# A four-layer graph network on one core: new lags and engine orders in the passes over edges

### What is the reference?

```python
edge_index = jnp.stack([src, dst])
x = _layernorm(x + _L0(x, edge_index, ...))          # attention, score = exp(clip(K[src]*Q[dst]))
x = _layernorm(x + _L1(x, edge_index, edge_attr_64)) # (x[src] + mlp(edge_attr)) * edge_weight, summed by dst
x = _layernorm(x + _L2(x, edge_attr_3, edge_weight)) # equivariant messages from xs[src], xv[src]
x = _layernorm(x + _L3(x, src, dst))                 # a = f_src[src] + f_dst[dst]; softmax by dst and feature

# L0
dot = jnp.sum(K[src] * Q[dst], axis=-1, keepdims=True) / np.sqrt(D)
score = jnp.exp(jnp.clip(dot, -5.0, 5.0))
wV = segment_sum(V[src] * score, dst); Z = segment_sum(score, dst)
# L3
e = jnp.where(a >= 0, a, 0.2 * a)
ex = jnp.exp(e - segment_max(e, dst)[dst])
rst = segment_sum(f_v[src] * ex / segment_sum(ex, dst)[dst], dst)
```

### Which lines change?

The stage lists of the four gathering passes get new lags and a new order. In edges0 the 0/1 matrix `sel_t` gets five buffers instead of two, and the sums of a group are issued in two halves around the queries. In edges1 two of the four loads of edge attributes per group are issued by ACT instead of SP, and `select` moves one step back. In edges2 the ring `h2` grows from two to five. In edges3_max the stages behind the gather move one step back, with a new order; its `sel_t` keeps two buffers. edges3 and the gather itself keep their code.

```diff
-        def scatter(self, g, parts):
-            for i in range(GROUP):
+        def scatter(self, g, parts, items=range(GROUP)):
+            for i in items:
...
-        def __init__(self, ps, s_used):
+        def __init__(self, ps, s_used, places=2):
...
-            self.sel_t = ps.sb("sel_t", [P, 2, GROUP, P])
+            self.sel_t = ps.sb("sel_t", [P, places, GROUP, P])
...
         def turn(self, g):
             self.here(V, g)
-            if g.old(2):
-                V.wait_ge(self.s_used, g.upto(-2))
+            if g.old(self.places):
+                V.wait_ge(self.s_used, g.upto(-self.places))
...
     def edges0():
-            by_node = ByNode(ps, s_q)
+            by_node = ByNode(ps, s_q, SPAN)
...
-            def sums(g):
+            def sums_a(g):
                 PE.wait_ge(s_msg, g.upto(0))
                 PE.wait_ge(ps.s_sel, g.upto(0))
-                ps.scatter(g, lambda i: [(0, msg[:, g.at(SPAN), i, :])])
-
-            ps.run([(0, gather), (2, queries_to_edges), (5, sums), (6, ps.add(0)), (4, message),
-                    (6, ps.add(1)), (3, products), (6, ps.add(2)), (3, dot), (6, ps.add(3)), (3, score),
-                    (1, by_node.turn), (3, distance), (3, at_zero)])
+                ps.scatter(g, lambda i: [(0, msg[:, g.at(SPAN), i, :])], (0, 1))
+
+            def sums_b(g):
+                ps.scatter(g, lambda i: [(0, msg[:, g.at(SPAN), i, :])], (2, 3))
+
+            ps.run([(0, gather), (6, sums_a), (3, queries_to_edges), (6, sums_b), (3, distance), (3, at_zero),
+                    (1, by_node.turn), (6, ps.add(0)), (4, message), (6, ps.add(1)), (3, products), (6, ps.add(2)),
+                    (3, dot), (6, ps.add(3)), (3, score)])
...
     def edges1():
             def gather(g):
                 ps.gather(g, ps.s_sums[-1])
+                attributes(g, SP, SP_ENGINE, (0, 1))
+
+            def attributes(g, engine, kind, items):
                 u = g.at(SPAN)
...
                 if g.old(SPAN):
-                    SP.wait_ge(s_h, g.upto(-SPAN))
-                for i in range(GROUP):
-                    SP.dma_start(attr[0:ED, u, i, :], a["attr_rows"][ds(chunks[i], 1), :, :]
-                                 .rearrange("a k e -> (a k) e")).then_inc(s_attr[u], 16)
+                    engine.wait_ge(s_h, g.upto(-SPAN))
+                for i, chunk in zip(items, chunks):
+                    engine.dma_start(attr[0:ED, u, i, :], a["attr_rows"][ds(chunk, 1), :, :]
+                                     .rearrange("a k e -> (a k) e")).then_inc(s_attr[u], 16)
+
+            def attributes_by_act(g):
+                attributes(g, A, ACT_ENGINE, (2, 3))
...
-            ps.run([(0, gather), (1, hidden), (3, sums), (2, weighted), (4, ps.add(0)), (4, ps.add(1)),
-                    (4, ps.add(2)), (4, ps.add(3)), (0, ps.select)])
+            ps.run([(0, gather), (1, hidden), (3, sums), (2, weighted), (0, attributes_by_act), (1, ps.select),
+                    (3, ps.add(0)), (3, ps.add(1)), (3, ps.add(2)), (3, ps.add(3))])
...
     def edges2():
-            h2 = ps.sb("h2", [RH + 1, 2, 4 * P])
+            h2 = ps.sb("h2", [RH + 1, SPAN, 4 * P])
...
-                if g.old(2):
-                    A.wait_ge(s_w, g.upto(-2))
+                if g.old(SPAN):
+                    A.wait_ge(s_w, g.upto(-SPAN))
...
             ps.run([(0, gather), (1, hidden1), (3, hidden2), (5, weights), (7, sums),
-                    (2, silu1), (4, silu2), (5, distance), (5, at_zero), (6, by_direction), (6, by_scalars), (6, dot),
-                    (8, ps.add(0)), (6, m1), (8, ps.add(1)), (6, m2), (8, ps.add(2)), (6, m3), (8, ps.add(3))])
+                    (6, distance), (6, at_zero), (2, silu1), (4, silu2),
+                    (6, by_direction), (6, dot), (6, by_scalars), (6, m1), (6, m2), (6, m3),
+                    (8, ps.add(0)), (8, ps.add(1)), (8, ps.add(2)), (8, ps.add(3))])
...
     def edges3_max():
-            ps.run([(0, gather), (4, keep), (2, both_ends), (4, forward), (6, backward), (8, sums),
-                    (3, take), (7, only_last), (6, distance), (6, at_zero), (5, scan), (9, ps.add(0)), (9, ps.add(1)),
-                    (9, ps.add(2)), (9, ps.add(3)), (4, resets), (3, leaky), (1, by_node.turn)],
+            ps.run([(0, gather), (5, keep), (10, sums), (3, both_ends), (5, forward), (7, backward),
+                    (9, only_last), (4, take), (8, distance), (8, at_zero),
+                    (4, leaky), (6, scan), (10, ps.add(0)), (5, resets), (10, ps.add(1)), (10, ps.add(2)),
+                    (10, ps.add(3)), (1, by_node.turn)],
                    [(s, N_GROUPS // ROUND * 16) for s in s_kept])
```

More of the change, by code:

```diff
@@ L51 @@
 PE_ENGINE = mybir.EngineType.PE
+ACT_ENGINE = mybir.EngineType.Activation
 SP_ENGINE = mybir.EngineType.SP
@@ L916, in build @@
     class ByNode:
-        def __init__(self, ps, s_used):
-            self.ps, self.s_used = ps, s_used
+        def __init__(self, ps, s_used, places=2):
+            self.ps, self.s_used, self.places = ps, s_used, places
             self.near = ps.sb("near", [P, SPAN, GROUP, P + 1])
-            self.sel_t = ps.sb("sel_t", [P, 2, GROUP, P])
+            self.sel_t = ps.sb("sel_t", [P, places, GROUP, P])
             self.s_near = [ps.sem(f"near{u}") for u in range(SPAN)]
@@ L938, in turn @@
             self.here(V, g)
-            if g.old(2):
-                V.wait_ge(self.s_used, g.upto(-2))
-            V.tensor_scalar(self.sel_t[:, g.r2], self.near[:, g.at(SPAN), :, 1:], node_step[:], None, ALU.is_equal
+            if g.old(self.places):
+                V.wait_ge(self.s_used, g.upto(-self.places))
+            V.tensor_scalar(self.sel_t[:, g.at(self.places)], self.near[:, g.at(SPAN), :, 1:], node_step[:], None, ALU.is_equal
                             ).then_inc(self.s_t, 1)
@@ L973, in queries_to_edges @@
                 for i in range(GROUP):
-                    m = PE.matmul(bank[B_Q[g.r2]][:, i * P:(i + 1) * P], by_node.sel_t[:, g.r2, i, :],
+                    m = PE.matmul(bank[B_Q[g.r2]][:, i * P:(i + 1) * P], by_node.sel_t[:, g.at(by_node.places), i, :],
                                   side(ds(tiles[i], 1)).rearrange("p a d -> p (a d)"),
@@ L1040, in gather @@
                 ps.gather(g, ps.s_sums[-1])
+                attributes(g, SP, SP_ENGINE, (0, 1))
+            def attributes(g, engine, kind, items):
                 u = g.at(SPAN)
                 _, chunks = nc.values_load_multi_w_load_instructions(
-                    chunk_of[0:1, ds(g.n * GROUP, GROUP)], engines=(SP_ENGINE,), min_val=0, max_val=N_CHUNKS - 1,
-                    skip_runtime_bounds_check_because=CLIPPED)
+                    chunk_of[0:1, ds(g.n * GROUP + items[0], len(items))], engines=(kind,), min_val=0,
+                    max_val=N_CHUNKS - 1, skip_runtime_bounds_check_because=CLIPPED)
                 if g.old(SPAN):
-                    SP.wait_ge(s_h, g.upto(-SPAN))
-                for i in range(GROUP):
-                    SP.dma_start(attr[0:ED, u, i, :], a["attr_rows"][ds(chunks[i], 1), :, :]
-                                 .rearrange("a k e -> (a k) e")).then_inc(s_attr[u], 16)
+                    engine.wait_ge(s_h, g.upto(-SPAN))
[4 more added lines that the diff above has]
+                attributes(g, A, ACT_ENGINE, (2, 3))
             def hidden(g):
@@ L1151, in silu2 @@
                 A.wait_ge(s_h2, g.upto(0))
-                if g.old(2):
-                    A.wait_ge(s_w, g.upto(-2))
+                if g.old(SPAN):
+                    A.wait_ge(s_w, g.upto(-SPAN))
                 for h in range(2):
                     units = slice(h * RH, (h + 1) * RH)
-                    m = A.activation(h2[0:RH, g.r2, h * 2 * P:(h + 1) * 2 * P], hidden_bank(g, 1)[units, :], ACT.Silu,
+                    m = A.activation(h2[0:RH, g.at(SPAN), h * 2 * P:(h + 1) * 2 * P], hidden_bank(g, 1)[units, :], ACT.Silu,
                                      bias=b1[units, :])
@@ L1164, in weights @@
                 for i in range(GROUP):
-                    m = PE.matmul(bank[B_W[g.r2]][:, i * P:(i + 1) * P], h2[:, g.r2, i * P:(i + 1) * P], w2[:],
+                    m = PE.matmul(bank[B_W[g.r2]][:, i * P:(i + 1) * P], h2[:, g.at(SPAN), i * P:(i + 1) * P], w2[:],
                                   start=True, stop=True)
@@ L1267, in both_ends @@
                     PE.matmul(to, ident[:], ps.row(g)[:, i, 0:D], start=True, stop=False)
-                    m = PE.matmul(to, by_node.sel_t[:, g.r2, i, :],
+                    m = PE.matmul(to, by_node.sel_t[:, g.at(by_node.places), i, :],
                                   side(ds(tiles[i], 1)).rearrange("p a d -> p (a d)"),
@@ L1367, in to_edges @@
                 for i in range(GROUP):
-                    m = PE.matmul(bank[B_M[g.r2]][:, i * P:(i + 1) * P], by_node.sel_t[:, g.r2, i, :],
+                    m = PE.matmul(bank[B_M[g.r2]][:, i * P:(i + 1) * P], by_node.sel_t[:, g.at(by_node.places), i, :],
```

### What does the profiler show before the change?

One profiled execution on the slowest core, in us unless ns is written; L12 is line 12 of the kernel. 1 busy time (PEld: TensorE's weight loads), 2 busy tenths in 40 slices (PEclk: granted clock), 3 DMA queues, 4 the chain that ended last, 5 costly groups with the idle time before them and its releaser, 6 DMA issues. The chain is left out here.

```text
span 6068.2 us, 110546 instructions
## 1 busy us (share of the span) xinstructions
PE 4044.7 (67%) x23105; PEld 3469.5 (57%) x23106; DVE 3944.7 (65%) x9753; ACT 3028.4 (50%) x7943; POOL 3807.4 (63%) x3836
## 2 busy tenths in 40 slices
PE   1544444433666666655888888866878888699993
PEld 1444444433555555544666666646777777677772
DVE  5666666665444444344777777736777777688887
ACT  1344444432222222234666666625777777678884
POOL 1577777755777777614777777607777777444443
PEclk9778877776777777766998888988999999899996
DMA  3544444432333333201111111117777777677772
GB/s 91 162 155 153 151 152 154 155 108 66 78 78 78 78 77 78 64 13 50 55 55 55 55 55 55 47 38 236 261 259 261 260 262 259 203 249 250 250 250 84
DMA packets 451724, 824.76 MB, mean 136 GB/s; under 512 B 121836, under 2 KB 223618, under 8 KB 451364
## 3 DMA queue, kind: packets, MB, share of 16 engines
q1 hardware_dynamic: 304872, 469.72, 23.2%
q0 software_dynamic: 141696, 349.47, 19.7%
q10 hardware_dynamic: 5052, 4.43, 0.3%
HBM read 677.74 MB, written 143.81 MB: 135 GB/s over the span
## 5 line engine op out<-in xcount | busy, mean ns | idle before, releaser
L896 DVE TENSOR_TENSOR acc<-acc,banks 128x256 f32 (+2 forms) x4400 | 1610.4, 366 | 922.6 <-PE banks L875 521.4
L875 PE MATMUL banks<-e_msg,e_sel 128*128 128x256 f32 (+1 forms) x5280 | 1184.2, 372 | 11.3 <-DVE e_msg L1217 4.7
L875 PEld LDWEIGHTS banks<-e_msg,e_sel 128*128 128x128 f32 x5280 | 948.0, 210 | 98.4 <-DVE e_msg L1217 5.5
L813 POOL DMA_INDIRECT e_rows<-kv_t,e_index x800 | 784.9, 981 | 243.9 <-issue 239.9
L813 POOL DMA_INDIRECT e_rows<-x_t,e_index x800 | 777.6, 972 | 243.8 <-issue 242.6
L813 POOL DMA_INDIRECT e_rows<-up_t,e_index x800 | 776.6, 971 | 243.8 <-issue 238.0
L813 POOL DMA_INDIRECT e3m_rows<-fsv_t,e3m_index x800 | 767.4, 959 | 244.0 <-issue 240.0
L849 ACT ACTIVATE e_away<-node_iota,local 128x128 f32<-128x128 f32 x2640 | 844.1, 391 | 6.2
L974 PE MATMUL banks<-acc,e_sel_t 128*128 x1760 | 311.8, 332 | 583.1 <-DVE e_sel_t L941 582.4
L1065 ACT ACTIVATE e_rows<-banks,e_rows 128x128 f32<-128x128 f32 x880 | 252.5, 371 | 883.6 <-PE banks L1056 401.1
L1056 PE MATMUL banks<-e_w,e_attr 65*128 65x128 f32 x1760 | 286.3, 315 | 519.3 <-DMA e_attr<-in_attr_rows 393.3
(11 more groups left out here) (197 smaller groups left out, 7861.6 us busy)
## 6 DMA issues: line engine op xcount, KB each, us to landing
e_near<-near_d SPq DMA_DIRECT2D x440, 258.0 KB, 5.4
edge_rows<-e3m_rows SPq DMA_DIRECT2D x220, 512.0 KB, 5.6
e_rows<-edge_rows SPq DMA_DIRECT2D x220, 512.0 KB
e3m_near<-near_d SPq DMA_DIRECT2D x220, 258.0 KB, 4.9
e_attr<-in_attr_rows SPq DMA_DIRECT2D x880, 32.0 KB
e_rows<-kv_t,e_index POOLq DMA_INDIRECT x800
e_rows<-x_t,e_index POOLq DMA_INDIRECT x800
e_rows<-up_t,e_index POOLq DMA_INDIRECT x800
```

Of the source, the lines that this page charges most:

```text
L813: G.indirect_dma_start(out=self.rows[:, u, i, 0:self.width], out_offset=None, in_=self.table, in_offset=bass.IndirectOffsetOnAxis(ap=index ...
L875: m = PE.matmul(bank[n_bank][:, col + at:col + at + rows.shape[1]], self.place_of_sel(g)[:, i, :], rows, start=True, stop=True)
L896: V.tensor_tensor(to, to, bank[n_bank][:, col:col + self.sums].unsqueeze(1), ALU.add).then_inc(self.s_added[i], 1)
```

### How fast was the old version?

| what | value |
|---|---|
| time before, median of 3 runs | 6,073.89 us (6,066.23 to 6,078.58) |
| profiled execution, its own time | 6,069.96 us |
| its span | 6,068.2 us |
| busy PE / DVE / POOL / ACT | 4,044.7 (67%) / 3,944.7 (65%) / 3,807.4 (63%) / 3,028.4 us (50%) |
| weight loads of PE (PEld), beside the matmuls | 3,469.5 us (57%) |
| mean granted clock of PE, full speed = 1 | 0.838 |
| DMA | 824.76 MB, 136 GB/s over the span |

### What did the forecast say?

The prediction took POOL's issue of gathers to bound the four gathering passes. Its sum was 6,074 - 4,490 + 4,490 with some -2 us, giving 6,072 us, range 6,045 to 6,094.

### What happened to the run time?

New time over old: 1.0066, so slower.

The changed kernel takes 6,110.77 us (median of 8 runs, 6,106.95 to 6,118.14), against 6,071.82 us for the kernel before on the same chip. The ratio is 1.0066 (95% interval 1.0055 to 1.0077): slower by 0.7%, or 39 us. The profiled execution of the changed kernel took 6,100.66 us, with a span of 6,098.9 us, 30.7 us more than the span of before.

The account below looks back on a forecast made before the run.

Parts of the forecast that it names:

- what bounds the passes: Four gathering passes: POOL's issue of 3,520 gathers, 1.26 to 1.29 us apiece, about 4,490 us, 74% of the span, sets the time.
- the loosened chains through PE: Four gathering passes: waits the change removes lie off the path; PE and DVE idle time moves elsewhere, POOL's pace stays.
- the near ring holding the maximum pass back: edges3_max: ring freed one step later by resets, step misses POOL's 5.06 us; 0.3 us over 220 steps, about 6,140 us; slower 0.16.
- the step that took the gathers' own time as unchanged: Four gathering passes: gather, its ring of ten and table are untouched, so 4,490 us goes out and 4,490 us comes back.
- the few gathers that last 1.1 to 1.4 us: Gathering passes: DVE's new order may shift these few long gathers, worth ten us either way.
- the drains: Pass ends after the last gather: attribute pass one step less, maximum pass one more, about 2 to 5 us each, opposite signs.

Follow-up runs that it names:

- e3m_run: Not a run: a buffer of edges3_max, written by DVE's scan (L1312 before, L1323 after) from e3m_reset, itself and banks.
- e3m_reset: Not a run: a buffer of edges3_max that the scan reads; resets fills its tile by subtracting two slices of near.
- e3m_sel_t: Not a run: the buffer `sel_t` of edges3_max, written by turn (L941 before, L942 after) from e3m_near and node_step.
- e3m_near: Not a run: the near buffer of edges3_max, loaded by DMA from near_d and read by turn.

### Why was the prediction wrong?

The prediction was 6,072 us, range 6,045 to 6,094, most likely no change; the kernel took 6,111 us, 0.7% more than before.

**The main cause** of the slowdown, worth about half of the 39 us, is DVE's new order in the pass edges3_max. POOL issues 880 gathers in that pass, one after another, and sets its time. A gather that starts while DVE runs resets (a subtraction of two SBUF tiles) or turn (the tensor_scalar that makes `sel_t`) is held, and ends 0.82 us after that instruction's end; a free one takes 0.95 us. The new order put resets and turn onto the starts of gathers: they stretched 38 gathers by 10.0 us in the trace before and 192 by 32.6 us after, and the gathers of the pass took 1,137.6 us instead of 1,116.6 us. With DVE's old order put back in this pass alone, lags and all other edits kept, the kernel took 6,088 us, ratio 1.0036 instead of 1.0066; with the new stage list of this pass as the only edit of the kernel before, it took 6,087 us against 6,068 us. With resets and turn replaced by reductions of one SBUF tile in the same place (resets 0.69 us either way, turn 0.68 us instead of 0.51; the kernel then leaves out the segment resets and the destination term of this layer), no gather in the loop lasted over 0.96 us and the changed kernel took 6,077 us.

**Right: what bounds the passes.** The prediction said that POOL's issue of gathers bounds the four gathering passes, and that the loosened chains through PE lie off the path. That held: POOL's waits for semaphores in edges0 and edges3_max are the same 5.2 and 4.3 us, and the idle time before a gather stayed at 305 ns. The rival that it named, the near ring holding the maximum pass back, did not come about: it would have shown as a wait of POOL. The near loads do come later for DVE, which waits 56.8 us for them in 300 us of the changed kernel, but POOL does not see that.

**Wrong: the step that took the gathers' own time as unchanged.** The prediction's sum takes 4,490 us of gathers out and puts 4,490 us back, because the gather's code is untouched; DVE's new order, it said, "may shift the few gathers that last 1.1 to 1.4 us, ten us either way". The long gathers were seen and priced as noise. They were neither few nor noise: before, 420 of the 3,520 gathers of the four passes were stretched, by some 87 us in all without the one of 4.7 us, and 395 of them met a DVE instruction with two SBUF inputs, or turn, at their start. Their number depends on the order of DVE's list, which is what the change rewrites. The term was worth +21.0 us in edges3_max alone, +24.8 us over the four passes in the profiled executions, not zero within ten.

That the old order paid so little of this cost was luck, not design. In it, turn began 1.20 us after resets, with leaky between them, and gathers start 1.25 us apart. So where resets fell just behind the start of a gather, turn did too. In the new order three adds lie between the two, and 1.66 us or more; then one of them tends to be running when a gather starts. In the traces, 87 of the 220 resets and 86 of the 220 turns of this pass began within 0.05 us of a gather's start before, where almost all cost nothing, and 9 and 20 after. The timing of DVE's waits moved as well: before, DVE stopped at the scan, for PE (34.6 us in 300 us), and after, at turn, for the near rows, as the rows of DVE over 4,460 to 4,760 us show (busy us, mean ns, idle before and its end; the kernel before first). That the order raised the count is shown by the run with the order put back. How the starts moved is read from the traces; which of these waits put them there was not tested.

```profile
L1312 DVE TENSOR_TENSOR_SCAN e3m_run<-e3m_reset,e3m_run,banks 128x512 f32<-128x512 f32 x59 | 74.9, 1269 | 34.6 <-PE banks L1321 34.6
...
L941 DVE TENSOR_SCALAR e3m_sel_t<-e3m_near,node_step 128x512 f32<-128x512 f32 x59 | 32.0, 542 | 3.5 <-DMA e3m_near<-near_d 3.3
```

```profile
L1323 DVE TENSOR_TENSOR_SCAN e3m_run<-e3m_reset,e3m_run,banks 128x512 f32<-128x512 f32 x60 | 76.1, 1269 | 0.3 <-PE banks L1332 0.2
...
L942 DVE TENSOR_SCALAR e3m_sel_t<-e3m_near,node_step 128x512 f32<-128x512 f32 x60 | 30.8, 513 | 57.4 <-DMA e3m_near<-near_d 56.8
```

**Wrong: the drains.** The prediction looked at the number of steps: one less for edges1, one more for edges3_max, 2 to 5 us each. In fact edges1's drain, the time from the last gather to the last add, rose by 1.0 us and edges3_max's fell by 3.8 us, so both signs were wrong, while edges2's, which the sum left out, rose by 6.8 us. There the adds were gathered at the end of DVE's list, where each waits for the last one, and a step of DVE grew from 3.86 to 4.84 us. With the list of edges2 put back alone the kernel took 6,098 us, 13 us less than the changed one.

**What stays open.** Put back one at a time, the lists of edges3_max and edges2 give back 17 and 13 us by their ratios, some 30 of the 39 us; the remaining 9 us lie within the uncertainty of these ratios (7 to 9 us each) or in edges0 and edges1, which were not undone separately. A second way to share out the loss agrees: with the one-input reductions in both kernels, so that edges3_max has no stretched gathers in either, they still differ by 0.30% (1.0011 and 0.9981 of the kernel before), 18 us; the other 0.36%, 22 us, goes with the stretching in edges3_max. The kernel with all lists put back together was not run.

### What carries over to other kernels?

Where POOL sets the pace by issuing indirect DMAs, look at the spread of one DMA's duration, not only its mean and its waits: a tail above a steady floor (here 0.95 us, with a tail up to 1.46 us) is lost time on the path, and another engine's instructions may be its cause. Before reordering an engine that is "off the path", ask which of its instructions can hold the one that is on it; here a tensor_tensor with two SBUF inputs on DVE cost up to 0.5 us of POOL, one with an input from PSUM cost none, and a tensor_scalar over one SBUF tile (turn) cost up to 0.26 us. A longer step that the bound engine hides during a pass is paid in the drain behind it.

### What did the runs show of the hardware that was not expected?

- With the two instructions replaced in edges3_max, each of the 800 gathers of 128 rows in its loop took 0.942 to 0.958 us on POOL, in both kernels, with the DMA engines busy 0.79 of the time. Where a DVE instruction of the two kinds was running at a gather's start, in any pass, the gather ended 0.82 us after it (898 of 909 gathers in the two traces were stretched).
- A resets instruction that begins between 0.05 us before and 0.25 us after a gather's start cost the gather nothing in edges3_max of the changed kernel (50 gathers, 0.945 us on average); one begun 0.05 to 0.10 us before it cost the most (8 gathers, 1.43 us). The edge is not sharp: in the kernel before one begun 0.04 us before the start made a gather of 1.46 us.
- Replacing the two instructions by one-input reductions in one pass made the kernel before 0.19% faster (0.9981, 0.9972 to 0.9991), although turn then took longer on DVE (0.68 us instead of 0.54).
